# A recommendation tower: new order of ids, table picks and one-hot ring, and feature 3 read by one-hot products

**Profiler page.** One profiled execution on the slowest core, in us unless ns is written; L12 is line 12 of the kernel. 1 busy time (PEld: TensorE's weight loads), 2 busy tenths in 40 slices (PEclk: granted clock), 3 DMA queues, 4 the chain that ended last, 5 costly groups with the idle time before them and its releaser, 6 DMA issues.

```text
span 416.5 us, 14111 instructions
## 1 busy us (share of the span) xinstructions
PE 356.3 (86%) x6154; PEld 322.8 (77%) x6154; DVE 243.7 (59%) x752; ACT 127.9 (31%) x220; POOL 261.4 (63%) x280
## 2 busy tenths in 40 slices
PE   3159668409999999999999999999999999999876
PEld 2149557309988998899888988898789887998766
DVE  3446982084992499339932994299419961860211
ACT  2233352001433242424341433143224432343200
POOL 5777557777777777777777777777777777000000
PEclk9556788558999999999999999999999999999978
DMA  6499314435443343335434543454344444300230
GB/s 165 110 241 250 80 31 114 122 108 113 107 110 81 79 114 97 85 79 120 94 84 84 122 91 83 86 123 91 81 89 104 109 83 93 59 20 3 55 52 2
DMA packets 69917, 39.73 MB, mean 95 GB/s; under 512 B 51602, under 2 KB 63069, under 8 KB 69840
## 3 DMA queue, kind: packets, MB, share of 16 engines
q1 hardware_dynamic: 58153, 20.02, 22.9%
q0 software_dynamic: 8704, 17.84, 16.2%
q10 hardware_dynamic: 2999, 0.97, 1.2%
HBM read 33.08 MB, written 5.72 MB: 93 GB/s over the span
## 4 chain that ended last, share of the span: by engine, by line
PE 49%; DVE 31%; DMA 8%; SPq 5%; issue 4%; ACT 1%; ACTq 1%; DVEq 0%
DVE hot L517 28%; PE pE L365 16%; PE pM L408 12%; PE pG L384 10%; PE pM L420 6%; PE pE L353 4%; DMA late<-in_tbl_dram 3%; SPq L257 3%; DMA ids_bc<-ids_rows 2%; PE pM L430 2%; DVE parts L546 1%; DMA ids_rows<-ids_f 1%; DVE late L488 1%; ACT parts L623 1%; SPq L205 1%
## 5 line engine op out<-in xcount | busy, mean ns | idle before, releaser
L337 POOL DMA_INDIRECT rows<-in_tbl_dram,ids_all x272 | 260.5, 958 | 92.2 <-issue 82.0
L517 DVE TENSOR_SCALAR hot<-ids_bc,row_of 125x256 fp32r<-125x256 f16 x672 | 207.4, 386 | 22.5 <-DMA ids_bc<-ids_rows 22.5
L365 PE MATMUL pE<-hot,parts 125*128 125x256 f32 x1344 | 187.7, 298 | 24.6 <-DVE hot L517 12.7
L365 PEld LDWEIGHTS pE<-hot,parts 125*128 125x128 f32 x1344 | 174.9, 202 | 30.3 <-issue 23.0
L596 ACT COPY embT<-pE 128x256 f32<-128x256 f32 x80 | 54.6, 683 | 155.5 <-PE pE L365 110.7
L384 PEld LDWEIGHTS pG<-embT 128*26 128x26 f32 x4096 | 46.0, 106 | 36.9 <-issue 21.5
L384 PE MATMUL pG<-embT 128*26 128x26 f32 x4096 | 55.5, 194 | 21.3 <-DVE late L488 12.2
L600 ACT COPY embT<-pE 128x512 f32<-128x512 f32 (+2 forms) x80 | 52.7, 671 | 27.9 <-PE pE L353 27.9
L408 PE MATMUL pM<-late 125*128 125x256 f32 (+3 forms) x216 | 52.3, 388 | 3.6 <-DMA late<-ctx_rows 2.3
L488 DVE COPY late<-pG 128x416 f32<-128x416 f32 x16 | 9.5, 591 | 65.0 <-PE pG L384 65.0
L353 PE MATMUL pE<-ident,rows 128*128 128x128 f32 x272 | 44.1, 282 | 2.7 <-DMA rows<-in_tbl_dram,ids_all 2.6
(11 more groups left out here) (24 smaller groups left out, 45.5 us busy)
## 6 DMA issues: line engine op xcount, KB each, us to landing
scratch<-late SPq DMA_DIRECT2D x62, 84.5 KB
ids_bc<-ids_rows SPq DMA_DIRECT2D x14, 320.0 KB, 6.8
rows<-in_tbl_dram,ids_all POOLq DMA_INDIRECT x272
rows<-in_tbl_dram SPq DMA_DIRECT2D x6, 448.0 KB
late<-in_tbl_dram SPq DMA_DIRECT2D x2, 560.0 KB
late<-in_tbl_dram SPq DMA_DIRECT2D x2, 448.0 KB
ids_bc<-ids_rows ACTq DMA_DIRECT2D x2, 320.0 KB, 9.3
w_sb<-in_W_top_dram SPq DMA_DIRECT2D x1, 512.0 KB
```

What stands on the lines that cost most here:

```text
L337: pool.indirect_dma_start(rows[n][:, SLOT[f], :], None, tables[f], bass.IndirectOffsetOnAxis(ids_all[:, t, f:f + 1], 0))\
L365: last = nc.tensor.matmul(to, parts[k][0:VP, part, D * c:D * c + D], hot[0:VP, (NPICK * i + k) % NHOT, c, :], start=(c + part == 0), stop= ...
L517: last = nc.vector.tensor_scalar(hot[0:VP, n % NHOT, c, :], ids_bc[0:VP, k, :], row_of[KINDS.index(VC[k])][0:VP, c:c + 1], None, ALU.is_equal)
```

**Starting point.**

| | before |
|---|---|
| median of three runs | 416.12 us |
| profiled execution | 418.43 us, span 416.5 us |
| PE busy | 356.3 us (86%) |
| DVE busy | 243.7 us (59%) |
| ACT busy | 127.9 us (31%) |
| POOL busy | 261.4 us (63%), 272 gathers |
| one-hot products (L365) | 1344, 187.7 us busy |
| PE waits for the copy of pG at L488, once | 12.2 us |
| PE waits for one-hots (L517) | 12.7 us, the longest 9.0 us |
| DMA | 39.73 MB, mean 95 GB/s |
| granted TensorE clock, mean | 0.91 |

**Task.**

```python
e = jnp.stack([tbl_0[ids[:, 0]], tbl_1[ids[:, 1]], ..., tbl_26[ids[:, 26]]], axis=1)   # (2048, 27, 128)
dot = jnp.einsum('bnd,bmd->bnm', e, e)
idx = [i * 27 + j for j in range(1, 27) for i in range(j)]
z = dot.reshape(2048, 27 * 27)[:, idx]                                                  # 351 products
h = jnp.concatenate([z, dense_ctx], axis=1)                                             # 367 columns
h = jnp.maximum(h @ W_top1 + b_top1, 0.0)                                               # 512
h = jnp.maximum(h @ W_top2 + b_top2, 0.0)                                               # 256
y = h @ W_top3
```

**Change tried.** Feature 3 (1250 rows, ten chunks) leaves the gathers and becomes an eleventh picked table: 94 chunks a pair instead of 84, 188 one-hot products instead of 168, 16 gathers a tile instead of 17. The ids are cast, stored and spread tile by tile in five series. The one-hot buffer becomes a ring of 27 chunks in place of three slots of ten. The first three picks of pair i+1 are placed between the parts of `multiply(i, 1, ...)`, and layers 2 and 3 of pair i-2 between the picks of pair i. At the start, only table 0 is loaded ahead of the ids, w2, w3 and the biases are loaded before the last tables, the ids of pair 1 are loaded before or between the loads of W1, and the loads of W1 start once seven tables are split, not ten.

```diff
-PICKED = (0, 4, 5, 6, 12, 17, 18, 24, 26, 25)
+PICKED = (0, 6, 5, 12, 18, 24, 4, 17, 26, 25, 3)
-NHOT = 3
+RING = 27
+HOT = [sum(VC[:k]) for k in range(NPICK)]
+HOT_PAIR = sum(VC)
+AHEAD = 3
-GATHER = [(1, 2, 3), (7, 8, 9, 10), (11, 23), (13, 14, 15, 16), (19, 20, 21, 22)]
+ID_SERIES = [(0, 6, 12, 18), (5,), (24, 25, 26), (4, 17), (3,)]
+GATHER = [(8, 9, 10, 11), (1, 2), (13, 14, 15, 16), (7, 19), (20, 21, 22, 23)]
...
-USUAL = [("pick", 0, 0), ("pick", 0, 1), ("rows", 0, 0), ("pick", 0, 2), ...
+USUAL = [("pick", 0, 0), ("pick", 0, 1), ("pick", 0, 2), ("pick", 0, 3), ("pick", 0, 4), ("rows", 0, 0), ...
...
             load_table(0)
-            load_table(1)
-            sp.wait_ge(ids_bc_begun, HALVES)
-            for k in range(2, min(ROOM_AFTER)):
+            sp.wait_ge(ids_bc_begun, 1)
+            for k in range(1, 6):
                 load_table(k)
+            sp.wait_ge(ctx_turned, 1)
+            load_table(6)
             sp.wait_ge(ctx_copied, PAIRS)
             sp.dma_start(ctx_rows, ctxT.rearrange("p i m -> p (i m)")).then_inc(ctx_rows_stored, 16)
-            for k in range(min(ROOM_AFTER), NPICK):
-                load_table(k)
-            sp.wait_ge(part_v, NPICK)
-            (loads of W1)
             (loads of w2, w3, b1, b2)
+            for k in ROOM_AFTER:
+                load_table(k)
             sp.wait_ge(ctx_rows_stored, 16)
+            load_table(NPICK - 1)
+            for a in range(HALVES):
+                sp.wait_ge(ids_rows_stored[a], 16)
             load_ids_bc(1, 0)
+            sp.wait_ge(part_v, W1_AFTER)
+            (24 loads of W1)
             load_ids_bc(1, 1)
+            (19 more loads of W1)
...
             for part in range(4):
                 multiply(0, 0, part)
-            for part in range(3):
-                multiply(0, 1, part)
+                if part == 1:
+                    pick(1, 0)
+            pick(1, 1)
+            multiply(0, 1, 0)
+            multiply(0, 1, 1)
+            pick(1, 2)
+            multiply(0, 1, 2)
+            multiply(0, 1, 3)
             pe.wait_ge(w_loaded, 16 * W_DMAS)
             for i in range(1, PAIRS):
-                fill(i, USUAL[:1])
-                multiply(i - 1, 1, 3)
-                fill(i, USUAL[1:PHASE])
+                fill(i, USUAL[AHEAD:4])
+                if i >= 2:
+                    layer2(i - 2, 0)
+                fill(i, USUAL[4:5])
+                if i >= 2:
+                    layer2(i - 2, 1)
+                fill(i, USUAL[5:8])
+                if i >= 2:
+                    layer3(i - 2)
+                fill(i, USUAL[8:PHASE])
...
-                layer2(i - 1, 0)
-                multiply(i, 1, 0)
-                layer2(i - 1, 1)
-                multiply(i, 1, 1)
-                multiply(i, 1, 2)
-                layer3(i - 1)
-            multiply(LAST, 1, 3)
+                for part in range(AHEAD):
+                    if i < LAST:
+                        pick(i + 1, part)
+                    else:
+                        (layer2(i - 1, part) if part < C2 else layer3(i - 1))
+                    multiply(i, 1, part)
+                multiply(i, 1, 3)
...
-            second_part(0)
-            second_part(1)
             for k in range(NPICK):
+                second_part(k)
                 make_hot(0, k)
-                if k + 2 < NPICK:
-                    second_part(k + 2)
             dve.wait_ge(ctx_rows_stored, 16)
-            for k in range(NHOT):
+            dve.wait_ge(part_v, NPICK)
+            make_hot(1, 0)
+            make_hot(1, 1)
+            copy_round_v(0, 0)
+            for k in range(2, 2 * AHEAD):
                 make_hot(1, k)
-            for h in range(2):
-                copy_round_v(0, h)
+            copy_round_v(0, 1)
```

More of the change, by code:

```diff
@@ L43 @@
 LOADS = BLOCKS - 1 + 2 + 1
-PICKED = (0, 4, 5, 6, 12, 17, 18, 24, 26, 25)
-VOCAB = tuple(1250 if f in (5, 25) else 1000 for f in PICKED)
+PICKED = (0, 6, 5, 12, 18, 24, 4, 17, 26, 25, 3)
+VOCAB = tuple(1250 if f in (3, 5, 25) else 1000 for f in PICKED)
 NPICK = len(PICKED)
@@ L53 @@
 PARTS = 2
-NHOT = 3
+RING = 27
+HOT = [sum(VC[:k]) for k in range(NPICK)]
+HOT_PAIR = sum(VC)
+AHEAD = 3
 HALVES = 2
 PH = NPICK // HALVES
-GATHER = [(1, 2, 3), (7, 8, 9, 10), (11, 23), (13, 14, 15, 16), (19, 20, 21, 22)]
+PICKS_OF_HALF = [PH, NPICK - PH]
+ID_SERIES = [(0, 6, 12, 18), (5,), (24, 25, 26), (4, 17), (3,)]
+ID_COLUMN = {f: n for n, f in enumerate(f for g in ID_SERIES for f in g)}
+ID_ROWS = TILES * NPICK // HALVES
+GATHER = [(8, 9, 10, 11), (1, 2), (13, 14, 15, 16), (7, 19), (20, 21, 22, 23)]
 NTG = len(GATHER)
@@ L64 @@
 assert sorted([*SLOT, *PICKED]) == list(range(NF))
[L67 to L72, removed]
+USUAL = [("pick", 0, 0), ("pick", 0, 1), ("pick", 0, 2), ("pick", 0, 3), ("pick", 0, 4), ("rows", 0, 0), ("pick", 0, 5),
+         ("rows", 0, 1), ("pick", 0, 6), ("rows", 0, 2), ("pick", 0, 7), ("rows", 0, 3), ("pick", 0, 8), ("rows", 0, 4),
+         ("pick", 0, 9), ("pick", 0, 10), *(("rows", 1, g) for g in range(NTG))]
+FIRST = [("rows", 0, 0), ("pick", 0, 0), ("rows", 0, 1), ("pick", 0, 1), ("rows", 0, 2), ("pick", 0, 2), ("rows", 0, 3),
+         ("pick", 0, 3), ("pick", 0, 4), ("rows", 0, 4), ("pick", 0, 5), ("rows", 1, 0), ("pick", 0, 6), ("rows", 1, 1),
+         ("pick", 0, 7), ("rows", 1, 2), ("pick", 0, 8), ("rows", 1, 3), ("pick", 0, 9), ("pick", 0, 10), ("rows", 1, 4)]
 BANKS = len(USUAL)
@@ L82, in series @@
 def series(features):
-    step = features[1] - features[0]
+    step = features[1] - features[0] if len(features) > 1 else 1
     return slice(features[0], features[-1] + 1, step)
@@ L89, in build @@
     ctx_tiles = dense_ctx.rearrange("(p t) c -> p t c", t=TILES)
-    ids_rows = nc.dram_tensor("ids_rows", (NPICK, BATCH), F16, kind="Internal").ap()
+    ids_rows = nc.dram_tensor("ids_rows", (TILES, NPICK, P), F16, kind="Internal").ap()
     ctx_rows = nc.dram_tensor("ctx_rows", (CTX, BATCH), F32, kind="Internal").ap()
@@ L106, in build @@
         ids_all = sb("ids_all", [P, TILES, NF], I32)
-        ctx_all = sb("ctx_all", [P, TILES, CTX])
         rows = [sb(f"rows_{n}", [P, NG, D]) for n in range(BUFFERS)]
@@ L115, in build @@
         ident = sb("ident", [P, P])
-        ids_f32 = sb("ids_f32", [P, NPICK, TILES])
-        ids_f16 = sb("ids_f16", [PH * TILES, HALVES, P], F16)
-        ids_bc = sb("ids_bc", [P, NPICK, 2 * P], F16)
+        ids_f32 = sb("ids_f32", [P, TILES, NPICK])
+        ids_f16 = sb("ids_f16", [ID_ROWS, HALVES, P], F16)
+        ids_bc = sb("ids_bc", [P, 2, NPICK, P], F16)
         row_of_i32 = [sb(f"row_of_i32_{c}", [P, c], I32) for c in KINDS]
@@ L121, in build @@
         parts = [sb(f"parts_{k}", [P, PARTS, VC[k] * D], F32R) for k in range(NPICK)]
-        hot = sb("hot", [P, NHOT, max(VC), 2 * P], F32R)
+        hot = sb("hot", [P, RING, 2 * P], F32R)
         late = sb("late", [P, NI * 2 * GROUPS + JS * 2 * P + (C1 + C2) * 2 * P + JS * H1])
@@ L138, in build @@
         ctxT = late[0:CTX, 0:BATCH].rearrange("p (i m) -> p i m", i=PAIRS)
+        ctx_all = late[:, BATCH + 3072:BATCH + 3072 + TILES * CTX].rearrange("p (t c) -> p t c", t=TILES)
         small, large = min(VC) * D, max(VC) * D
@@ L143, in build @@
         d, e = rooms[1][:, 0:small], rooms[1][:, small:2 * small]
-        table_f32 = [rooms[0][:, 0:small], rooms[0][:, small:2 * small], a, d, e, b, c, d, e, a]
+        table_f32 = [rooms[0][:, 0:small], rooms[0][:, small:2 * small], a, d, e, b, c, d, e, a, late[:, 0:large]]
         ROOM_AFTER = {7: 3, 8: 4, 9: 2}
+        W1_AFTER = 7
         pE = [ps(f"pE_{n}", [P, P, 4]) for n in range(NE)]
@@ L151, in build @@
         pY = pM[0][:, 1, 0:2]
-        pI = [pM[n][0:PH * TILES, 0, 0:P] for n in range(HALVES)]
+        pI = [pM[n][0:ID_ROWS, 0, 0:P] for n in range(HALVES)]
         w_loaded = sem("w_loaded")
@@ L159, in build @@
         ids_f16_made = sem("ids_f16_made")
-        ids_rows_stored = sem("ids_rows_stored")
+        ids_rows_stored = [sem(f"ids_rows_stored_{a}") for a in range(HALVES)]
         ids_bc_begun = sem("ids_bc_begun")
@@ L245, in load_ids_bc @@
             def load_ids_bc(i, a):
-                sp.wait_ge(hot_made, NPICK * (i - 1) + PH * (a + 1))
-                sp.dma_start(ids_bc[:, PH * a:PH * a + PH, :],
-                             ids_rows[PH * a:PH * a + PH, 2 * P * i:2 * P * i + 2 * P].partition_broadcast(P))\
+                sp.wait_ge(hot_made, NPICK * (i - 1) + PH + a * PICKS_OF_HALF[1])
+                sp.dma_start(ids_bc[:, :, PH * a:PH * a + PICKS_OF_HALF[a], :],
+                             ids_rows[2 * i:2 * i + 2, PH * a:PH * a + PICKS_OF_HALF[a], :].partition_broadcast(P))\
                   .then_inc(ids_bc_loaded[a], 16)
@@ L290, in _ @@
                          allow_slow_non_contiguous=True).then_inc(w_loaded, 16)
+            for k in ROOM_AFTER:
+                load_table(k)
             sp.wait_ge(ctx_rows_stored, 16)
+            load_table(NPICK - 1)
+            for a in range(HALVES):
```

(96 more changed lines are left out.)

**Effect.** The kernel now needs 3.4% less time.

The changed kernel takes 401.72 us, the median of four runs (400.70 to 405.91), against 416.85 us for the kernel before. The ratio is 0.9661, with a 95% interval of 0.9589 to 0.9733. The prediction was 412 us, between 404 and 420: the direction was right, and the gain, 15 us, was more than three times the forecast one, 4 us. The profiled execution took 405.91 us, 4.2 us more than the median, so stretches are compared between traces and totals between medians.

A forecast was written before the change was run, and what follows sets the result against it. TensorE at full clock was taken to bound the kernel from pair 1 on. 416 us plus 12 over six periods minus 16 at the start gave 412 us, between 404 and 420, with 0.60 for faster.

The forecast's parts named there:

- The sum: Whole kernel: 416 us plus 12 over six periods, minus 16 at the start, end unchanged, gives 412 us.
- The wait behind the weights: Start of pair 1: its ids wait behind W1 loads, landing at 84.7 us; loading them early lets one-hots start sooner.
- The stall that I named as the way to 420 us: Start: longer pair 0 and late second half of pair 1's ids stall VectorE; only 8 us gained, 420 us.
- Where VectorE goes on after pair 0: End of pair 0: VectorE goes on to pair 1 near 68 us, with the eleventh table.
- The waits inside pair 1: Pair 1 before layer 1: waits for TensorE and gram copies add about 4 us to 29.8 us of one-hots.
- The price of the eleventh table in a pair: Each pair: 20 more one-hot products, 2.66 us, less two transposes, 0.22 us: 2.4 us more.
- the waits hidden there: Each pair: picks between the parts of multiply hide small waits for gram copies, an estimated 0.4 us.
- Fewer gathers shorten nothing by themselves: Each pair: 32 gathers instead of 34 free GpSimd, which only just kept up at 42.5 us; no time gained.

**Why the prediction was right in direction and too small in size.**

**The main cause.** The kernel, at 401.7 us after 416.9, became faster because VectorE, which sets the pace of the first 100 us, lost two waits there. The ids of pair 1 had stood in SyncE's queue behind 43 loads of W1, which in turn waited until all tables were split, and VectorE idled 20.0 us for them in one piece; and in pair 0 the second part of table k+2 stood ahead of the one-hots of table k+1, which tied VectorE to ScalarE's split and that to TensorE's pick, 14.6 us of waits. Layer 1 of pair 1 starts at 99.2 us instead of 120.6. With the ids put back behind W1, and W1 behind all tables, the changed kernel took 415.5 us instead of 401.7; with only VectorE's old order in pair 0 put back it took 413.6. Each of the two takes away most of the 15 us, so both are needed: the 21 us won at the start are what is left after the eleventh table, without which layer 1 of pair 1 starts another 10 us earlier.

**The sum.** Forecast were 16 us less at the start and 12 more over the six periods. The traces have 21.4 less, 8.4 more and 0.6 more at the end, 12.4 us less in all; the remaining 2.7 of the 15.1 us lie between the profiled executions and the medians.

**The wait behind the weights: right.** I read that the ids of pair 1 landed at 84.7 us behind the loads of W1 and that moving them would start the second pair earlier. The two moved loads alone, in the kernel before, gave 407.7 us against 415.8, and the wait of VectorE for ids fell from 22.5 to 2.2 us. The stall that I named as the way to 420 us, by the second half of these ids, did not come: VectorE waits 1.2 us for ids in the first 105.

**Where VectorE goes on after pair 0: wrong, the main miss.** I put the point at which VectorE is done with pair 0 and goes on to pair 1 near 68 us, because of the eleventh table; in the kernel before it was done at 64.9. It came at about 56.5 us (26 chunks run from 53.43 for 8.04 us, and the first ten of them belong to pair 0). I took pair 0's length as given by its work and never looked at how VectorE spent it. VectorE was busy for only 28.1 of the 40 us from 20 to 60, and for all 40 after. VectorE's busy time is the third of the pairs; the kernel before:

```profile
20.00:40.00 20.00, 14.60 (x68) 13.42 (x69) 11.88 (x29) 6.33 (x9) 15.42 (x16) 0.52 1.01 250
40.00:60.00 20.00, 13.66 (x86) 12.74 (x85) 16.21 (x40) 9.07 (x13) 9.78 (x10) 0.82 0.29 67
```

and the changed one:

```profile
20.00:40.00 20.00, 13.55 (x100) 11.89 (x100) 20.00 (x50) 11.71 (x18) 15.24 (x16) 1.00 1.05 248
40.00:60.00 20.00, 13.37 (x95) 12.60 (x96) 20.00 (x53) 7.16 (x11) 15.31 (x16) 0.93 0.61 148
```

The diff showed the moved `second_part` lines, and I gave them no term. With these lines alone put back, VectorE's wait for first parts rose from 3.9 to 13.3 us and the last pick of pair 0 ended at 68.4 us instead of 60.6.

**The waits inside pair 1: too small.** For TensorE and the gram copies I allowed 4 us beside 29.8 us of one-hots. The one-hots took 29.3 us, and waits with the two gram copies 10.6, of which 9.7 is one wait for the first parts of multiply. This took back half of what the step above gave: forecast 104.5, measured 99.2.

**The price of the eleventh table in a pair: near; the waits hidden there: too small.** The sum was 2.4 us of products and transposes less 0.4 us of hidden waits, 12 us over six periods. It is 8.4. Ten tables in the same new order give a period of 41.25 us, so the eleventh costs 2.7, and the order saves 1.3 where I had 0.4. The groups of one period of the kernel before and of the ten-table one, taken from start to start, place the 1.3: the last rows of a pair's first phase held TensorE 1.21 us for four transposes, where four take 0.36 in the new order, since the one-hots behind them were late (0.85), and layer 2 took 3.74 us between the parts of multiply against 3.27 among the picks (0.47). So the larger part comes from one-hots that are ready earlier, and not from the waits for gram copies that I named. No run took the two apart.

**Fewer gathers shorten nothing by themselves: not contradicted.** No run changed the gathers alone. With ten tables and all 272 gathers the kernel takes 380.6 us, 21 us less, and TensorE waits for rows 11.9 us in the first 60 (8.5 with the eleventh table), never in the six periods, and once at the end, for 2.5. Between the profiled executions the eleventh table costs 10 us before layer 1 of pair 1 and 16 us in the six periods, 26 in all (21 between the medians). I had given its part at the start no number of its own.

**What the head brings: nothing that shows.** The earlier read of the ids of pair 0, with table 1 loaded behind it, is something the prediction did not count. With the old head put back the kernel took 404.6 us (400.9 to 405.5), with the new one 401.7 (400.7 to 405.9); the ratios to the kernel before are 0.9646 and 0.9661.

**TensorE's clock.** Before, it was granted 0.52 of its speed from 20 to 40 us, near the 1.2 GHz level, and sixteen products took 3.75 us there (at 30.11); after, the same stretch has 1.00, 2.4 GHz, and sixteen take 2.15. Neither kernel kept TensorE busy in it (14.6 and 13.6 of 20 us). The Trainium skill, in "TensorE: Matmul & The Clock Gate", section "What's actually happening", says that throttled is the default and that activity lifts it. The traces agree in part: the low stretches of the first 100 us, 0.52 to 0.82 before, 0.93 and 0.81 after, hold or follow waits of TensorE (after, the clock reads 0.50 from 65 to 70 us, behind 5 us in which TensorE had work for 2.94). But why 13.6 busy us got 1.00 in one kernel and 14.6 got 0.52 in the other, the runs do not show. With VectorE's old order, a slow pick lengthens the very chain that VectorE waits on. In the run with that order put back, three slow picks on the chain account by estimate for 4 of the 7.9 us by which pair 0 grew longer. Whether the order would cost as much at full clock was not tested.

The Trainium skill, in "Trainium Kernel Development and Optimization", section "Performance Expectations", warns that matmul busy time is a bad metric for the distance to the best possible time because matmuls are pipelined. This case agrees that matmuls overlap: before, the mean one-hot product lasts 298 ns, while a chain of twenty takes 2.66 us, 133 ns each. And over six periods at a granted clock of 1.00 the ten-table kernel, faster by 7.8 us there, shows 245.9 us busy against 249.9 for the same 4574 products.

**Left open.** Six executions of the changed kernel fell in two groups, 400.7 to 402.3 us and two at 405.5 and 405.9. Only one of the latter was profiled, so what differs is not known; it is part of why the spans differ by 12.4 us and the medians by 15.1. Open too is how the gain of the ids divides between their place in the queue and the earlier start of the loads of W1: no run changed the start alone.

**What to carry to other kernels.**

In a start-up phase, list what the busiest engine waits for and in what order each queue and engine takes its work, before counting the work that a change adds: here putting back one of two small reorderings cost 13.8 or 11.9 us, and an eleventh table costs 21. When two engines hand work back and forth, an instruction placed ahead of need waits in order like any other, so put it directly before its use if its input arrives only then. A redesign that comes with an added load should be timed without the load as well; here the better kernel is the one with ten tables.

**What was not expected of the hardware.**

- TensorE's first pick ran at half speed while the granted clock of the stretch read 1.00: in the changed kernel sixteen products from 15.84 us took 3.76 us (235 ns each), and the next sixteen, from 21.09, took 2.15 (134 ns each). The clock column reads 1.00 even for the stretch from 15.8 to 19.7 us taken by itself, so the product time says more than it in such a place.
- Small waits can cost more than their length. With picks moved from between to behind the parts of multiply, one profiled execution had 12.2 us more idle time and 12.1 us more busy time for the same instructions, with the mean granted clock down from 1.00 to 0.95. It was the longest of ten runs, 428.0 us with a median of 423.8, so the busy part may be less in a usual one.
- The same amount of ids landed sooner once they were stored by tile and then feature instead of by feature: a load of 320 KB took 6.8 us to landing before and 3.9 after, by the pages' DMA issues, and all packets of the run fell from 69917 to 63424, 512 of them by the fewer gathers. That the layout is the reason was not tested alone.
